# One-hots for relation matrices: a ring of three batches, made three half ticks ahead of their builds

## What was changed

The one-hots lie in a ring of three batches instead of two. A batch is made three half ticks ahead of the build that uses it instead of one, and it waits for the builds of the batch three before it. To make room, the two float32r halves of the finished rows move to where the first features were, behind the pair codes; ScalarE therefore waits for the features' spill before the first RGCN and for the stores of all rows before the second.

```diff
+HOT_RING = 3
...
-            types_end, ("lo_dense_hot", [P, 2, BATCH, P], bf16), ("rel_hot", [P, 2, BATCH, REL_COLS], bf16),
+            types_end, ("lo_dense_hot", [P, HOT_RING, BATCH, P], bf16), ("rel_hot", [P, HOT_RING, BATCH, REL_COLS], bf16),
             ("stage", [P, 2, RELATIONS * NODE_TILES, STAGE_NODES], f8))
-        (table_halves, first_x1), first_x1_end = lay(stage_end, ("table_halves", [P, 2, RELATIONS * DENSE_ROW], f32r), ("first_x1", [P, 2, WINDOW], f32))
-        (lo_dense, rel_dense), rel_dense_end = lay(CODES, ("lo_dense", [P, DENSE_PAIRS], f32), ("rel_dense", [P, DENSE_PAIRS], f32))
+        (first_x1,), first_x1_end = lay(stage_end, ("first_x1", [P, 2, WINDOW], f32))
+        (lo_dense, rel_dense, table_halves), rel_dense_end = lay(
+            CODES, ("lo_dense", [P, DENSE_PAIRS], f32), ("rel_dense", [P, DENSE_PAIRS], f32), ("table_halves", [P, 2, RELATIONS * DENSE_ROW], f32r))
...
+        HOT_LEAD = 3
...
-            batches_at.setdefault(couple_half(2 * b) - 1, []).append(b)
+            batches_at.setdefault(max(0, couple_half(2 * b) - HOT_LEAD), []).append(b)
...
-                    mm = pe.matmul(couple_banks[0][:, q, 0:REL_COLS], lo_dense_hot[:, b % 2, m + q, :], rel_hot[:, b % 2, m + q, :], start=True, stop=True)
+                    mm = pe.matmul(couple_banks[0][:, q, 0:REL_COLS], lo_dense_hot[:, b % HOT_RING, m + q, :], rel_hot[:, b % HOT_RING, m + q, :], start=True, stop=True)
...
+                if v == 0:
+                    act.wait_ge(x1_spilled, 16 * CHUNKS)
                 if v == 1:
-                    act.wait_ge(x1_spilled, 16 * CHUNKS)
                     act.wait_ge(window_psum, WINDOWS_1)
+                    for n in range(2):
+                        act.wait_ge(rows_out[n], 32 * TILES_OUT[n])
...
-                if b >= 2:
-                    vec.wait_ge(rel_psum, (b - 1) * BATCH // 2)
+                if b >= HOT_RING:
+                    vec.wait_ge(rel_psum, (b - HOT_RING + 1) * BATCH // 2)
```

More of the change, by code:

```diff
@@ L1265, in resnorm_gnn @@
         for b in range(REL_BATCHES):
-            batches_at.setdefault(couple_half(2 * b) - 1, []).append(b)
-        assert BATCH == 4 and couple_half(COUPLES + 2) < PLANS[0].half_ticks and all(couple_half(2 * b - 3) < couple_half(2 * b) - 1 for b in range(2, REL_BATCHES))
+            batches_at.setdefault(max(0, couple_half(2 * b) - HOT_LEAD), []).append(b)
+        assert BATCH == 4 and couple_half(COUPLES + 2) < PLANS[0].half_ticks and all(couple_half(2 * (b - HOT_RING) + 1) < couple_half(2 * b) - HOT_LEAD for b in range(HOT_RING, REL_BATCHES))
         iota_rel = bank[5][:, 0:REL_COLS]
@@ L1741, in dense_onehots @@
             def dense_onehots(b):
-                if b >= 2:
-                    vec.wait_ge(rel_psum, (b - 1) * BATCH // 2)
+                if b >= HOT_RING:
+                    vec.wait_ge(rel_psum, (b - HOT_RING + 1) * BATCH // 2)
                 for m in range(BATCH):
-                    vec.tensor_scalar(lo_dense_hot[:, b % 2, m, :], iota16[:, :], lo_dense[:, b * BATCH + m:b * BATCH + m + 1], None, ALU.is_equal)
-                    op = vec.tensor_scalar(rel_hot[:, b % 2, m, :], iota_rel, rel_dense[:, b * BATCH + m:b * BATCH + m + 1], None, ALU.is_equal)
+                    vec.tensor_scalar(lo_dense_hot[:, b % HOT_RING, m, :], iota16[:, :], lo_dense[:, b * BATCH + m:b * BATCH + m + 1], None, ALU.is_equal)
+                    op = vec.tensor_scalar(rel_hot[:, b % HOT_RING, m, :], iota_rel, rel_dense[:, b * BATCH + m:b * BATCH + m + 1], None, ALU.is_equal)
                 op.then_inc(rel_hot_made, 1)
```

## What the kernel has to compute

```python
def rgcn_conv(x, src, dst, etype, W, root, bias):   # R = 5
    n = x.shape[0]
    seg = dst * R + etype
    x_src = x[src]
    agg = jax.ops.segment_sum(x_src, seg, num_segments=n * R)
    cnt = jax.ops.segment_sum(jnp.ones((src.shape[0],), x.dtype), seg, num_segments=n * R)
    agg = jnp.where(cnt[:, None] > 0, agg / jnp.maximum(cnt, 1.0)[:, None], 0.0)
    agg = agg.reshape(n, R, -1)
    return jnp.einsum('nrd,rdk->nk', agg, W) + x @ root + bias

x = layernorm(x + sage(relu(sage(x))))
h = concatenate([x, node_emb[node_type]])            # 256 wide
h = relu(rgcn_conv(h, W1)); h = relu(rgcn_conv(h, W2)); h = rgcn_conv(h, W3)
out = layernorm(x + relu(h))
```

## The kernel as it stood

| | before |
|---|---|
| Profiled execution | 6248.51 us, its span 6246.7 us |
| PE matmuls busy | 4715.3 us (75%) |
| DVE busy | 3276.6 us (52%) |
| ACT busy | 3215.2 us (51%) |
| POOL busy | 3085.5 us (49%) |
| Chain that ended last, by engine | PE 46%, DVE 18%, ACT 4% |
| Of that, relation one-hots on DVE | rel_hot 9%, lo_dense_hot 3% |
| Evictions of builds on ACT | 896, 875.2 us, 977 ns each |
| Gathers of the groups on POOL | 2320 of src_rows, 998 ns each |
| rel_hot on DVE | 1792, 1297.6 us, 724 ns each |

### Profiler output for the unedited kernel

The page is one execution under the profiler, slowest core; times in us unless marked ns, Lnnn a source line. Parts: engine busy times, 40 slices in busy tenths (PEclk is TensorE's granted clock), DMA queues, the critical chain, the costliest instruction groups (busy, mean ns, idle before and its releaser), DMA issues.

```text
span 6246.7 us, 86461 instructions
## 1 busy us (share of the span) xinstructions
PE 4715.3 (75%) x30196; PEld 3245.2 (52%) x30196; DVE 3276.6 (52%) x7852; ACT 3215.2 (51%) x4502; POOL 3085.5 (49%) x3114
## 2 busy tenths in 40 slices
PE   2789899965555655665555565558999997999999
PEld 1566666633333333333333333336777775777777
DVE  5888851147777677676767767751122222222212
ACT  2566630013333333333333333327998897888887
POOL 5000000046556555555555555536777774777775
PEclk6799999976766667776777777668999998999999
DMA  3223326644344444444444444446777776666665
GB/s 87 112 113 124 134 113 240 225 128 125 104 142 120 108 129 122 113 131 115 117 119 135 117 126 133 113 119 225 259 259 254 226 254 220 208 209 210 210 209 163
DMA packets 629486, 994.44 MB, mean 159 GB/s; under 512 B 359122, under 2 KB 511324, under 8 KB 625212
## 3 DMA queue, kind: packets, MB, share of 16 engines
q1 hardware_dynamic: 159412, 552.80, 25.2%
q0 software_dynamic: 146944, 302.80, 17.8%
q10 hardware_dynamic: 322696, 133.28, 7.9%
HBM read 715.99 MB, written 272.14 MB: 158 GB/s over the span
## 4 chain that ended last, share of the span: by engine, by line
PE 46%; DVE 18%; ACT 4%; issue 3%; ACTq 2%; DMA 2%; SPq 1%; DVEq 1%; POOL 0%; POOLq 0%
PE couple_bank L1509 25%; DVE rel_hot L1747 9%; PE bank L1475 8%; PE couple_bank L1491 6%; DVE lo_dense_hot L1746 3%; ACT stage L1619 3%; ACTq L1630 2%; PE bank L1533 2%; PE bank L1557 2%; DVE ring L1760 2%; PE bank L1479 1%; SPq L1380 1%; DVE ring L1808 1%; DMA slices<-relations_d 1%; DVE scaled L1801 1%
## 5 line engine op out<-in xcount | busy, mean ns | idle before, releaser
L1460 POOL DMA_INDIRECT messages<-table,src_rows x2320 | 2314.4, 998 | 1557.1 <-PE bank L1479 809.4
L1297 ACT CAST lots<-slices 128x1024 fp32r<-128x1024 fp8e4 (+1 forms) x1750 | 1674.2, 1027 | 258.7 <-PE couple_bank L1509 221.2
L1619 ACT CAST stage<-couple_bank 128x980 fp8e4<-128x980 f32 x896 | 875.2, 977 | 1752.3 <-PE couple_bank L1491 1635.3
L1509 PE MATMUL couple_bank<-lots,pieces 128*128 128x512 f32 x6860 | 1714.6, 403 | 15.8 <-ACT lots L1297 15.6
L1491 PE MATMUL couple_bank<-rel_hot,lo_dense_hot 128*128 128x490 bf16 x1792 | 742.3, 508 | 953.8 <-DVE rel_hot L1747 561.0
L1509 PEld LDWEIGHTS couple_bank<-lots,pieces 128*128 128x128 f32 x6860 | 1256.7, 189 | 324.2 <-ACT lots L1297 55.7
L1747 DVE TENSOR_SCALAR rel_hot<-couple_bank,rel_dense 128x490 bf16<-128x490 f32 x1792 | 1297.6, 724 | 0.0
L1762 DVE TENSOR_TENSOR ring<-ring,bank 128x120 f32 x354 | 99.1, 280 | 1462.8 <-PE bank L1475 1459.7
L1460 POOL DMA_INDIRECT messages<-table,rel_rows x708 | 686.2, 969 | 337.7 <-issue 170.8
L1475 PEld LDWEIGHTS bank<-group_hot,messages 128*128 128x128 bf16 x9084 | 663.0, 116 | 305.5 <-issue 269.1
L1491 PEld LDWEIGHTS couple_bank<-rel_hot,lo_dense_hot 128*128 128x128 bf16 x1792 | 139.6, 114 | 1310.8 <-DVE rel_hot L1747 804.5
(11 more groups left out here) (270 smaller groups left out, 3976.8 us busy)
## 6 DMA issues: line engine op xcount, KB each, us to landing
slices<-relations_d SPq DMA_DIRECT2D x210, 768.0 KB
relations_d<-stage ACTq DMA_DIRECT2D x336, 240.0 KB
adjacency_d<-adjacency SPq DMA_DIRECT2D x15, 4704.0 KB, 14.5
adjacency<-adjacency_d SPq DMA_DIRECT2D x15, 4704.0 KB, 15.0
slices<-relations_d SPq DMA_DIRECT2D x70, 832.0 KB
pieces<-dense SPq DMA_DIRECT2D x42, 896.0 KB, 10.8
messages<-table,src_rows POOLq DMA_INDIRECT x2320
dense<-table_halves SPq DMA_DIRECT2D x49, 640.0 KB, 4.7
```

What stands on the lines that cost most here:

```text
L1297: return copy(to, of_slice[:, :, first:end, :])
L1460: pool.indirect_dma_start(messages[:, i % MESSAGES, t, 0:ROWS[v]], None, GATHERED[v], bass.IndirectOffsetOnAxis(ap=rows[:, e:e + 1], axis= ...
L1509: mm = pe.matmul(bank[DENSE_BANKS[K % 2]][:, 0:DENSE_COLS], pieces[M % PIECE_RING][:, tile % PIECE_TILES, half * P:(half + 1) * P], lots[l ...
L1619: act.copy(to, from_banks, saturate=False).then_inc(rel_evicted, 1)
```

## On the chip

The edit saved 4.2% of the run time.

The changed kernel takes 5984.98 us (median of 4 runs, 5977.73 to 5991.31); the kernel before takes 6250.65 us beside it. The ratio is 0.9575, with a 95% interval of 0.9557 to 0.9592: 4.25% or 266 us less. The profiled execution took 5991.31 us, its span 5989.5 us.

The account below looks back on a forecast made before the run. In the first RGCN no engine is full; a loop through VectorE and TensorE bounds it. 24.1 minus 10.6 minus 3 us leaves 10.5 us in each of 25 windows, about 260 us: 5985 us, between 5870 and 6150 us.

Parts of the forecast that it names:

- The batch's time lies in the loop: First RGCN: VectorE makes a batch only after adding the current group; a TensorE build waits 2.98 us for the last rel_hot.
- not all of the wait is won: First RGCN: builds right behind another still wait 1.07 us for the eviction, giving back 10.6 us a window.
- The gross term: First RGCN: TensorE's builds' wait for rel_hot, 511.7 us between 1300 and 3900 us, costs 24.1 us a window.
- The estimated 3 us a window for exposed stores and late scaling: First RGCN: ScalarE's stores, no longer hidden, and VectorE running behind TensorE at a window's scaling take 3 us a window.
- a lead of a tick and a half: First RGCN: with this lead a batch should be ready when its build comes, made by VectorE while TensorE works.
- the strongest way to a slower kernel: Window scaling, first RGCN: VectorE enters a batch later, TensorE waits as long as it gained; about 6270 us, slower 0.04.
- The wait of ScalarE for the stores of all rows: ScalarE's new wait, before the second RGCN: stands beside TensorE's own wait for the same stores, given nothing.

## Looking back

### Why the prediction was right

The forecast was 5985 us with a range of 5870 to 6150, on the ground that one-hots stand in a loop between VectorE and TensorE, and that a longer lead takes them out. The kernel took 5984.98 us. The main cause is the one named: TensorE's builds waited 561.0 us for one-hots in the first RGCN before and 21.4 us after, and that stage alone became shorter, 3036 to 2777 us. That it is the order of work was shown from both sides. With only the lead put back to one half tick, third slot and new places kept, the kernel took 6246.91 us (ratio 0.9995 to the kernel before). With only a lead of two half ticks in the old kernel's two slots it took 5979.35 us. It was neither VectorE's sum of work, for with 638 us of it taken away (the constant that the one-hots are compared with as f16 in SBUF, not as f32 in PSUM) the changed kernel gained only 95 us; nor the clock by itself, for when work of VectorE alone was added to the kernel before, TensorE's granted clock in this stage fell with the longer waits, from 0.71 to 0.68.

Point by point:

- "The batch's time lies in the loop": with one more comparison per batch, 327 us of VectorE's time in all, the old kernel took 239 us longer, 73% of it, and its builds waited 771.6 us for one-hots instead of 561.0.
- That not all of the wait is won, since a build then waits 1.07 us for the eviction: I took 10.6 us a window for it, 265 us in 25 windows. The wait for evictions rose by 262 us (392.6 to 654.7), about 230 of it since there were more of these waits, 619 for 354, and the rest since some lasted longer.
- The gross term, 24.1 us a window or 602 us for the wait for one-hots, was too large: 540 us went away, since the stage had 561.0 in all. It had been scaled from a stretch to all 25 windows, though the builds ran only from 1342 to 4164 us, 23 windows of 122.65 us.
- The estimated 3 us a window for exposed stores and late scaling, 75 us: TensorE's idle time apart from the builds rose by 90 us, of which 49.5 was for the scaling. What the exposed stores cost lies inside the rise of the eviction waits: by an estimate from the timelines some 32 of the 262 us are what waits lasted beyond the usual 1.16 us. With them this term is 122 us and not 75, and the eviction term 230 and not 265.
- Missing altogether was TensorE's own busy time: 72 us less, with a granted clock of 0.74 for 0.71.
- So the point is better than its terms. Measured, 540 less 262 less 90 plus 72 give 260; predicted, 602 less 265 less 75 gave 262. A gross term 62 us too large stood in for the 72 us of clock that I did not have. The hit within a microsecond is chance; the range is what the argument supports.
- The forecast counted on a lead of a tick and a half. One tick is enough, and two slots hold it (5979.35 us): the third slot and the moved rows cost memory and bought nothing in this order.
- I had named as the strongest way to a slower kernel that VectorE enters each window's scaling a batch later and TensorE waits for it as long as it gained. That was real in kind and small in size here: 49.5 us more. But it was underrated as a cost to remove. With the same kernel and only the window's finishing steps put ahead of the batch, the time was 5835.43 us, 150 us less, and with lead two in two slots 5899.36 us. In the old kernel that order gave 6272.53 us. Only in this order is the third slot or the third half tick of use, 64 us (5899.36 less 5835.43).
- The wait of ScalarE for the stores of all rows was taken as nothing, and cost nothing: the stages behind the first RGCN lasted 2024 us in both kernels.

Where the rest of the time in this stage lies, was followed by two more edits. With the compared constant in SBUF as f16 and the builds alternating between two pairs of PSUM banks, the waits for evictions fell from 654.7 to 132.1 us, but the kernel only reached 5848.89 us, since TensorE then waited 571.7 us for gathered rows (43.2 before). With the finishing steps ahead of the batch as well it took 5770.69 us.

One more comparison per batch still cost the changed kernel 151 us. On TensorE's side the stage, 145 us longer in the profiled executions, divides into 79 us more wait for the scaling, 64 more before the builds (106 more for one-hots, 44 less for evictions), 14 more busy time and some 12 less of other waits. What stays open is whether the third slot or the third half tick is worth the 64 us when the finishing steps go first.

### What to carry to other kernels

Where two engines wait for each other in turn, follow one turn of the loop in the timeline, and ask which work in it is not needed by the next turn; moving it one turn ahead in its own queue may cost no memory, so try the smallest lead in the buffers that are there. From a wait that is taken away subtract the wait that stands behind it, item by item; here half of 540 us went straight to the evictions, and later the evictions' own time went to the gathers. Once work has slack, let what has none go first in the same queue: that gave another 150 us, and cost 26 us in the kernel without the lead.

### What the runs showed of the hardware

Shorter waits made TensorE's own work shorter. In the first RGCN the same 1792 builds took 508, 473 and 463 ns each as the granted clock went from 0.71 to 0.74 and 0.78, and in the timeline of the changed kernel a couple of builds took 1.00 us at 2140.44, with a granted clock of 0.50 in that stretch, and 0.59 us at 2144.92, with 1.00: the lower and the higher of the two levels, 1.2 and 2.4 GHz. Before, 350 couples of the stage took about 0.6 us and 479 about 1.0; after, 492 and 373. Of the 157 us between the changed kernel and the same with the finishing steps ahead, 85 us were busy time. That a kernel gains this much beside the waits that it loses, I had not expected. It goes the other way too: 448 more comparisons on VectorE made TensorE's unchanged work in the kernel before 80 us longer, at 0.68 for 0.71.

A comparison of 490 columns with one value took 718 ns on VectorE with its constant in PSUM as f32, and 362 ns in SBUF as f16. GpSimd's gathers became longer beside it, 1020 to 1062 ns each in this stage (1009 to 1039 in the whole kernel). That the stage was denser did not do this: with the finishing steps ahead and the constant still in PSUM the stage was shorter yet, 2620 us for 2678, and its gathers took 1015 ns. So it was the comparison with its constant in SBUF as f16; whether place or format, no run tells.
